# Feed-forward step with four gate groups and then four up groups, silu within the step

## The edit

The 8 products of a step come as four gate groups and then four up groups, group g in bank g. ScalarE takes the first gate group at the head of the step and the first up group near its end, behind everything else it does in the step, and then does silu of the same step. VectorE adds three gate groups, then three up groups, each depending on the one just before, and multiplies by silu at once. `hid_hi` stays in the next step, now ahead of `modulate`. Amounts of work are the same.

```diff
--- before.py
+++ after.py
@@ -1652,9 +1652,16 @@
             nc.scalar.activation(down_full[:], y_sb[:, t, :], ACT.Square,
                                  accum_out=sum_sq[:, t:t + 1]).then_inc(squares_ready, 1)
 
+        def take_first(q, s, f, u):
+
+            act.wait_ge(part_done, 8 * q + 4 * u + 1)
+            wait(act, prod_ready, q - 1)
+            nc.scalar.activation(acc[s][u][:], part[0][:], ACT.Identity,
+                                 scale=scale[:, u, f, 0:1]).then_inc(acc_first, 1)
+
         def hidden(q, s):
 
-            act.wait_ge(acc_step, 6 * q + 5)
+            act.wait_ge(acc_step, 6 * q + 3)
             wait(act, hid_ready, q - 1)
             nc.scalar.activation(gate[s][:], acc[s][0][:], ACT.Silu).then_inc(silu_ready, 1)
 
@@ -1684,23 +1691,16 @@
                 s = slot(par, f)
                 if f == LAG and not first:
                     take_y(n - 1, TT - 1)
-                if f > 0 or not first:
-                    hidden(q - 1, 1 - s)
-                for u in range(2):
-
-                    act.wait_ge(part_done, 8 * q + u + 1)
-                    wait(act, prod_ready, q - 1)
-                    if first and f == 0:
-                        act.wait_ge(scale_ready, 1)
-                    nc.scalar.activation(acc[s][u][:], part[u][:], ACT.Identity,
-                                         scale=scale[:, u, f, 0:1]).then_inc(acc_first, 1)
+                if first and f == 0:
+                    act.wait_ge(scale_ready, 1)
+                take_first(q, s, f, 0)
                 if first and f == 0:
                     att["last_mean"](act, 2, TT - 1)
                     att["last_square"](act, 2, TT - 1)
+                if f > 0 or not first:
+                    hidden_hi(q - 1, 1 - s)
                 if not last and TURN_AT <= f < TURN_AT + KC:
                     modulate(n + 1, f - TURN_AT, 0, 1 - par)
-                if f > 0 or not first:
-                    hidden_hi(q - 1, 1 - s)
                 if first and f + 1 < FC:
                     expand(f + 1)
                 if not first:
@@ -1713,10 +1713,11 @@
                 if not last:
                     if NORM_AT <= f < NORM_AT + TT:
                         normalize(n + 1, f - NORM_AT)
+                take_first(q, s, f, 1)
+                hidden(q, s)
 
         def finish():
             q = NB * FC
-            hidden(q - 1, slot(1, FC - 1))
             hidden_hi(q - 1, slot(1, FC - 1))
 
             for t in range(TT):
@@ -1724,6 +1725,7 @@
                 wait(act, squares_ready, (NB - 1) * TT + t)
                 nc.scalar.activation(down_full[:], y[t][:], ACT.Square, scale=FP4_SCALE,
                                      accum_out=sum_sq[:, t:t + 1]).then_inc(squares_ready, 1)
+            act.wait_ge(y_gated, (NB - 1) * TT)
             for t in range(TT):
                 take_y(NB - 1, t)
 
@@ -1810,24 +1812,23 @@
                 s = slot(par, f)
                 if f == 0 and first:
                     dve.wait_ge(scale_ready, 1)
-                for g in range(1, KC):
-                    for u in range(2):
-
-                        dve.wait_ge(part_done, 8 * q + 2 * g + u + 1)
+                for u in range(2):
+                    for g in range(1, KC):
+
+                        dve.wait_ge(part_done, 8 * q + 4 * u + g + 1)
                         if g == 1:
                             dve.wait_ge(acc_first, 2 * q + u + 1)
                         else:
-                            dve.wait_ge(acc_step, 6 * q + 2 * (g - 2) + u + 1)
-                        nc.vector.scalar_tensor_tensor(acc[s][u][:], part[(2 * g + u) % 4][:],
+                            dve.wait_ge(acc_step, 6 * q + 3 * u + g - 1)
+                        nc.vector.scalar_tensor_tensor(acc[s][u][:], part[g][:],
                                                        scale[:, u, f, g:g + 1], acc[s][u][:],
                                                        ALU.mult, ALU.add).then_inc(acc_step, 1)
                         if not first and ROOT_AT <= f < ROOT_AT + 2:
-                            root(n - 1, 6 * (f - ROOT_AT) + 2 * (g - 1) + u)
-                        step = 6 * (f - 2) + 2 * (g - 1) + u
+                            root(n - 1, 6 * (f - ROOT_AT) + 3 * u + g - 1)
+                        step = 6 * (f - 2) + 3 * u + g - 1
                         if first and 0 <= step < att["LAST_CHAIN"]:
                             att["last_chain"](dve, step)
-                    if g == 1 and not (first and f == 0):
-                        product(q - 1, 1 - s)
+                product(q, s)
                 if first and f + 2 < FC:
                     unpack(f + 2)
                 if not last and TURN_AT <= f < TURN_AT + KC:
@@ -1836,7 +1837,6 @@
                     gate_y(n - 1, f - GATE_AT)
 
         def finish():
-            product(NB * FC - 1, slot(1, FC - 1))
             for step in range(12):
                 root(NB - 1, step)
 
@@ -1872,15 +1872,15 @@
             last.then_inc(turned, 1)
             owner[i] = (h_full_ready, n * KC + c + 1)
 
-        def gate_up(q, f, par, g):
-
-            for u in range(2):
-                i = (2 * g + u) % 4
-                claim(i)
+        def gate_up(q, f, par, i):
+
+            for m in (2 * i, 2 * i + 1):
+                u, g = m // KC, m % KC
+                claim(g)
                 w = gu_w[:, f, g, u, :]
-                split_matmul(nc, part[i][:], [(w, h_hi[par][:, g, :]), (w, h_lo[par][:, g, :])],
+                split_matmul(nc, part[g][:], [(w, h_hi[par][:, g, :]), (w, h_lo[par][:, g, :])],
                              True, True).then_inc(part_done, 1)
-                owner[i] = (acc_first, 2 * q + u + 1) if g == 0 else (acc_step, 6 * q + 2 * (g - 1) + u + 1)
+                owner[g] = (acc_first, 2 * q + u + 1) if g == 0 else (acc_step, 6 * q + 3 * u + g)
 
         def down(q, f, s, t):
 
@@ -1906,8 +1906,9 @@
                 owner[1] = att["recip_ready"], BATCH * JB
                 owner[3], owner[2], owner[0] = ((att["spread_read"], BATCH * JB * KC - 3 + i) for i in range(3))
             else:
-                for i in range(4):
-                    owner[i] = (acc_step, 6 * n * FC - 3 + i)
+                owner[0] = acc_first, 2 * n * FC
+                for i in range(1, 4):
+                    owner[i] = acc_step, 6 * n * FC - 3 + i
             pe.wait_ge(h_ready, (n + 1) * KC)
             for f in range(FC):
                 q = n * FC + f
```

## The computation

```python
h = _layernorm(x) * (1 + cb) + sb
# FP4 weights; w_gu has one scale for each output and each group of 128 inputs
gate_up = jnp.einsum('bsh,oh->bso', h, w_gu)        # 512 -> 2 * 1408
gate, up = gate_up[..., :I], gate_up[..., I:]
hid = silu(gate) * up
y = jnp.einsum('bsi,hi->bsh', hid, w_down)          # 1408 -> 512
rms = jnp.sqrt(jnp.mean(y * y, axis=-1, keepdims=True) + EPS)
x = x + gb * (y / rms)
```

## The kernel as it stood

| | |
|---|---|
| time, median of 3 runs | 1083.79 us (1081.37 to 1083.88) |
| profiled execution, own time | 1082.66 us |
| span of that execution | 1081.0 us |
| PE / PEld / DVE / ACT / POOL busy | 1035.6 / 800.9 / 833.9 / 528.6 / 229.6 us |
| granted TensorE clock, mean | 0.992 |
| PE busy, 700 to 1000 us | 297.6 of 300 us |
| PE busy, 470 to 580 us | 106.9 of 110 us |
| PE busy, 1000 to 1081 us | 64.6 of 81 us |

### Profiler output for the unedited kernel

The page is one execution under the profiler, slowest core; times in us unless marked ns, Lnnn a source line. Parts: engine busy times, 40 slices in busy tenths (PEclk is TensorE's granted clock), DMA queues, the critical chain, the costliest instruction groups (busy, mean ns, idle before and its releaser), DMA issues. The chain is left out here.

```text
span 1081.0 us, 16684 instructions
## 1 busy us (share of the span) xinstructions
PE 1035.6 (96%) x5668; PEld 800.9 (74%) x5668; DVE 833.9 (77%) x1547; ACT 528.6 (49%) x886; POOL 229.6 (21%) x193
## 2 busy tenths in 40 slices
PE   3998999999999999999999999999999999999993
PEld 2776777878777877557787877877878878778882
DVE  4655887888788768679868878878878779788785
ACT  4535463525342544465565464464554654654542
POOL 0000201200120012335511321312312313214222
PEclk9999999999999999999999999999999999999997
DMA  9514302412221214345300030110210210201103
GB/s 346 218 50 138 127 24 94 147 59 99 88 79 66 92 73 143 108 166 176 103 7 34 1 128 2 53 75 1 90 39 1 87 40 0 88 1 36 54 1 127
DMA packets 29897, 88.11 MB, mean 82 GB/s; under 512 B 5236, under 2 KB 6644, under 8 KB 24312
## 3 DMA queue, kind: packets, MB, share of 16 engines
q1 hardware_dynamic: 26840, 72.22, 19.9%
q10 hardware_dynamic: 1968, 7.56, 1.8%
q0 software_dynamic: 1008, 7.34, 1.6%
HBM read 64.48 MB, written 22.63 MB: 81 GB/s over the span
## 5 line engine op out<-in xcount | busy, mean ns | idle before, releaser
L1821 DVE SCALAR_TENSOR_TENSOR acc<-bank,scale,acc 128x512 f32<-128x512 f32 x528 | 369.7, 745 | 106.5 <-PE bank L114 92.3
L114 PE MATMUL bank<-h_hi,gu_w 128*128 128x512 f32 x704 | 283.8, 403 | 1.8 <-DVE acc L1821 1.1
L114 PE MATMUL bank<-h_lo,gu_w 128*128 128x512 f32 x704 | 276.8, 393 | 0.0
L114 PE MATMUL bank<-down_w,hid_hi 128*128 128x512 f32 x704 | 217.4, 390 | 1.5 <-POOL hid_lo L1602 1.4
L1602 POOL TENSOR_TENSOR hid_lo<-gate,hid_hi 128x512 fp32r<-128x512 f32 x88 | 114.2, 1297 | 405.7 <-ACT hid_hi L1664 405.7
L114 PEld LDWEIGHTS bank<-h_hi,gu_w 128*128 128x128 f32 x704 | 131.9, 187 | 43.2 <-ACT h_full L1640 10.0
L114 PEld LDWEIGHTS bank<-down_w,hid_hi 128*128 128x128 f32 x704 | 131.7, 188 | 32.4 <-POOL hid_lo L1602 2.0
L114 PEld LDWEIGHTS bank<-h_lo,gu_w 128*128 128x128 f32 x704 | 132.2, 188 | 29.6 <-issue 0.2
L1664 ACT ACTIVATE hid_hi<-gate 128x512 fp32r<-128x512 f32 x88 | 55.7, 633 | 173.0 <-DVE gate L1804 173.0
L114 PE MATMUL bank<-down_w,hid_lo 128*128 128x512 f32 x352 | 139.0, 395 | 0.0
L1695 ACT ACTIVATE acc<-bank,scale 128x512 f32<-128x512 f32 x176 | 110.9, 682 | 8.0 <-PE bank L114 5.9
(11 more groups left out here) (186 smaller groups left out, 1599.5 us busy)
## 6 DMA issues: line engine op xcount, KB each, us to landing
x_in<-x_after_attention SPq DMA_DIRECT2D x8, 1028.0 KB, 4.8
x_res<-x_after_attention SPq DMA_DIRECT2D x8, 1028.0 KB, 6.4
x_in<-in_x SPq DMA_DIRECT2D x8, 1024.0 KB, 5.1
x<-in_x SPq DMA_DIRECT2D x7, 1024.0 KB, 5.4
out<-o_sb POOLq DMA_DIRECT2D x7, 1024.0 KB, 9.0
words<-in_gu_down_words SPq DMA_DIRECT2D x22, 256.0 KB, 2.7
gate_up_values<-words SPq DMA_DIRECT2D x22, 256.0 KB, 2.1
gu_w<-gate_up_values SPq DMA_DIRECT2D x11, 512.0 KB, 8.0
```

The costliest lines, as they stand in the source:

```text
L114: last = nc.tensor.matmul(out, stationary, moving, start=start_first and i == 0, stop=stop_last and i == len(parts) - 1)
L1821: nc.vector.scalar_tensor_tensor(acc[s][u][:], part[(2 * g + u) % 4][:], scale[:, u, f, g:g + 1], acc[s][u][:], ALU.mult, ALU.add).then_in ...
```

## Measured

Run time went up by 1.1%.

| | before | after |
|---|---|---|
| time, median | 1083.84 us (1081.37 to 1084.13) | 1095.38 us (1094.67 to 1095.71) |
| span of the profiled execution | 1081.0 us | 1093.7 us |
| PE / DVE / ACT / POOL busy | 1035.6 / 833.9 / 528.6 / 229.6 us | 1040.9 / 857.7 / 535.7 / 230.0 us |

The kernel became slower by 11.5 us; the ratio is 1.0111, 95% interval 1.0093 to 1.0128. No instruction was added to the feed-forward part, yet VectorE is busy 24 us longer; the page shows it in the accumulations (369.7 us before, 394.7 after), which overlap less at their ends now that each waits for the one before it.

A forecast was written before the change was run, and what follows sets the result against it. TensorE was taken as the bound, its matmuls without a gap, so the change only adds or removes bank waits. The terms 7 + 3.5 + 1 - 4 gave +7.5 us: 1091 us, range 1081 to 1101.

The forecast's parts named there:

- waits behind ScalarE's late up eviction, steps 1 and 2: In each of 7 blocks TensorE waits 0.55 us, then 0.4 us, for two banks: 1.0 us a block, 7 us added.
- VectorE's chain in the steps with gating: VectorE's six chained accumulations, product and gating take 6.5 us against TensorE's 6.46: 0.5 us a block, 3.5 us added.
- first block: In the first block, VectorE's chained accumulations were estimated to add 1 us.
- transposes and modulation earlier, steps 4 to 7: Transposes skip two first-eviction waits, modulation may end earlier: 4 us credited of 10.0 us that weight loads waited for h_full.
- a ring through GpSimd's expansion: First block paced by unpacking, expansion, copy, eviction, accumulations, about 7.4 us; moving expansion would shorten it 3 to 5 us.
- The tail: At the kernel's end nothing changes, since the last up group still ends the chain.
- The strongest way to the other side: All 10.0 us of h_full waits go, gating free, step 1 half cost: 1077 us; chance of faster 0.13.

## Review

### Why the prediction was right, and where its sum was off

The forecast was slower, 1091 us within 1081 to 1101; the measured time is 1095.4 us, 11.5 us more than before. The direction and the main mechanism held, and the sum (+7.5 us) was 4 us short. Term by term, in the profiled executions (us):

| | forecast | measured |
|---|---|---|
| waits behind ScalarE's late up eviction, steps 1 and 2 | +7 | +6.5 |
| VectorE's chain in the steps with gating | +3.5 | 0.0 |
| first block | +1 | +4.6 |
| transposes and modulation earlier, steps 4 to 7 | -4 | -0.3 |
| step 3 | none | +0.9 |
| first step behind the loop's jump | none | +1.1 |
| attention, tail | 0 | +0.3, -0.5 |
| sum (measured terms rounded) | +7.5 | +12.7 |

That the sum came as near as it did is partly luck: 3.5 us too much for the gating and 3.6 us too little for the first block cancel.

- **Main cause, as forecast.** ScalarE works in order, and the change put its taking of the first up group out of the bank (the first up eviction) behind the taking of the third y tile, which is ready only when TensorE ends the third quarter of step 1's down product. TensorE then waits for the bank. The forecast was 0.55 us and 0.4 us of waiting, 1.0 us in each of 7 blocks, 7 us. The trace shows steps 1 and 2 longer by 6.1 us over blocks 1 to 6, 1.0 us a block, and by 0.4 us in block 7, which has no normalization. With that one y tile moved behind the up eviction the kernel took 1085.3 us, 10.1 us less than the changed kernel; with the normalization of that step moved too, 1081.9 us, 13.5 us less. The 13.5 us are 6.5 in steps 1 and 2, 0.9 in step 3 and 6.0 in step 4, and the waits in steps 3 and 4 were not forecast.
- **The credit of 4 us for earlier transposes and modulation** was the step of the reasoning that failed. It had two parts. The transposes no longer wait for first evictions: that held (8.2 us of such waits from block 1 on before the change, none with it), and steps 5 and 6 fell from about 7.55 to 7.1 us. But the modulation behind them was to end earlier and to save part of the 10.0 us that weight loads waited for the bank it reads. From block 1 on, that wait rose from 8.5 to 14.6 us, all of it in step 4 (2.1 to 8.2 us), which went from 7.56 to 8.14 us and took the gain back. The reason is that the lateness of step 1 isn't over with step 2. A late product makes `hid_hi` late, and the squares, the normalization and the next up eviction stand behind it in ScalarE's queue; in step 4 it is the modulation that stands behind it. With the y tile and the normalization moved, step 4 takes 7.1 us (7.4 in two of six blocks) and steps 4 to 6 of blocks 1 to 6 take 6.4 us less than before the change. So a gain of this kind was there once nothing was late, but it comes from the transposes: the wait for the modulated bank is 9.1 us in that kernel, no less than the 8.5 before.
- **3.5 us for the gating steps** was wrong: steps 8 to 10 take 6.45 to 6.46 us and step 7 about 7.1 us, as before, in every block but the first (which has no gating). VectorE's accumulations are even further apart than the sum took (0.76 to 0.79 us rather than 0.745), but the banks' slack takes all of it.
- **1 us for the first block** was mis-sized: it cost 4.6 us (74.7 to 79.3). VectorE has little slack there (24.6 of 25 us busy in its fullest stretch before the change). With the dependence between neighbouring accumulations taken out of the first block alone (two groups left out of the sum), the block came to 77.2 us and the kernel to 1093.1 us, 2.3 us less. The other half isn't settled. It isn't the amount of VectorE's work: without the dependence VectorE is busy 67.6 us of that block, and 67.9 before the change. What grew is waiting: TensorE's weight loads wait 9.1 us there for accumulations, against 2.8 before the change and 12.0 with it. What in the new order makes them wait isn't shown; moving the expansion of the down weights behind the up eviction changed the time by only 0.2 us, so a ring through GpSimd's expansion isn't the cause.
- **The tail** was said not to change: it is 0.5 us shorter.
- **The strongest way to the other side** was 1077 us, with all waits for the modulated bank gone, gating free and step 1 at half cost. The gating was free, but the waits for that bank never fell below 8.4 us in the kernels read. With the up eviction moved ahead of the expansion, the y tiles, the squares and the normalization in every step, and all the rest of the change kept, the kernel took 1081.0 us, 0.25% faster than before (ratio 0.9975, interval 0.9965 to 0.9985), with 8.4 us of that wait left. Gate first, then up, isn't what costs most of the 11.5 us; the place of one eviction in ScalarE's queue is.

The Trainium skill, in "Perfetto Trace Analysis", section "Optimization Strategy", advises to find the gaps of the engine that should be saturated and the semaphore that each is blocked on. Here those gaps name ScalarE's eviction (0.78 us before a weight load in step 2) and VectorE's accumulation (0.49 us) as last releasers; the order of ScalarE's queue, with a 1.01 us wait for TensorE in it, is what stands behind both.

### What to carry to other kernels

An in-order engine that frees a buffer for the bound engine should do so before it does anything that waits for the bound engine itself; where such a wait can't go away, put the releasing work ahead of it. When a wait makes a step late, follow the lateness until a step with slack absorbs it: here 1 us of waiting from step 1 came back as 1.05 us in step 4, and hid a gain of about 6 us over six blocks. And before crediting a saved wait, see which of several waits in that place the change takes away: here it was that of the transposes for their bank, not that for the bank they fill. Sum VectorE's work for the fullest stretch by itself, with the start-to-start distance of operations that depend on each other.

### What the runs showed of the hardware

**Distance of dependent accumulations.** Accumulations of 128x512 with a PSUM source that alternate between two targets start 0.66 us apart ((2.72 - 0.75) / 3). When each waits for the one just before, they start 0.76 us ((4.55 - 0.75) / 5) to 0.79 us ((2.32 - 0.75) / 2) apart, and 0.81 us in the first block ((4.82 - 0.75) / 5); the duration of one stays at 0.75 us. With the dependence taken away there, six fell from 4.82 to 4.04 us. The Trainium skill, "VectorE: DVE Perf Modes", section "The DRAIN you can't avoid", reports that a semaphore behind each of eight copies costs nothing extra. It doesn't say what it costs when the next operation also waits for it; these runs show 0.10 to 0.13 us for each such wait, and 0.15 us in the first block.

**Small VectorE operations beside GpSimd.** A tensor_tensor of 128x12 took 0.15 to 1.08 us. In the kernel with the up eviction ahead (first row VectorE's, second GpSimd's timeline, fenced apart):

```profile
486.00 1.08 DVE L409 TENSOR_TENSOR last_work<-last_work 128x12 f32<-128x12 f32 x1
```

```profile
485.76 1.29 POOL L1573 TENSOR_TENSOR down_w<-down_full,down_w 128x512 fp32r<-128x512 f32 x1 [2.02 <-ACT down_w L1622]
```

It ends at 487.08, when GpSimd's operation does (487.05). That fits what the Trainium skill says in "SBUF — State Buffer", section "SBUF: two separate sides", of a port pair that a VectorE operation in a 2-port perf mode or with two SBUF inputs and a GpSimd operation lock against each other. The kernel before shows the same: of the 17 small operations of this chain in its first block, 8 took 0.33 to 0.76 us, and each of them ended 0.03 us after a GpSimd operation; the other 9 took 0.15 to 0.16 us. All 17 took 6.7 us before the change and 7.3 us with it, so this isn't the first block's unexplained half.

**The longer step at the loop's jump.** Step 0 of block 4 takes 7.5 to 7.8 us in every kernel with the new order and 6.46 in the one before. VectorE is idle for 1.80 us there, although the product in its bank had ended at 772.88, ScalarE's eviction at 773.23 and VectorE's own work at 773.87:

```profile
775.67 4.55 DVE L1823 SCALAR_TENSOR_TENSOR acc<-bank,scale,acc 128x512 f32<-128x512 f32 x6 [1.80 <-PE bank L114]
```

Then a weight load waits 1.26 us for the accumulation. What VectorE waits for, the trace doesn't show, and it wasn't tried.
